# Row sums folded on GpSimd, and transposed blocks evicted three to one by ScalarE and VectorE

### What does this kernel compute?

```python
x = x + gnn0(layernorm(x), adj)      # A = adj + I; deg = row sums of A;
                                     # elu((A * deg^-1/2[:,None] * deg^-1/2[None,:]) @ x @ w)
x = x + moe0(layernorm(x))           # top 2 of 16 experts, relu, layernorm behind
x = x + gnn1(layernorm(x), adj)      # filt = tanh(adj*adj) * (adj > 0), the 350 largest of each row;
                                     # relu(filt @ (tanh(x @ W_proj + b) @ W_gcn) + b)
x = x + moe1(layernorm(x))           # top 2 of 16 experts, silu(x @ w1) * (x @ w2) @ w3
# x: 2048 x 128 f32, adj: 2048 x 2048 f32 (sparse, non-negative)
```

### What does the change do?

GpSimd adds the two halves of each row tile into a folded tile of 1,024 columns (in `xmoe`, two buffers), and ScalarE sums the folded tile. The fold, no longer the sum, frees the row tile's buffer. The scales of a group now stand in GpSimd's order behind the fold of the next group's first tile. ScalarE evicts blocks 1 to 3, VectorE block 0. The waits are renumbered to fit.

```diff
--- before.py
+++ after.py
@@ -186,7 +186,8 @@
         b1_rows = slot_flat[0:E, 0:F]
         iota_i = slot_flat[:, F:F + 2 * E + SLOTS + NT].bitcast(i32)
         hidT = hbuf[:, 2:4, :]
-        junkA = wide[:, :, :].rearrange("p a n -> p (a n)").bitcast(bf16)
+        junkA = wide[:, 0, :].bitcast(bf16).rearrange("p (t d) -> p t d", d=D)
+        folded = [xmoe[:, h * NT // 2:(h + 1) * NT // 2, 0:D] for h in range(2)]
         junkV = hbuf[:, :, :].rearrange("p a n -> p (a n)").bitcast(bf16)
 
         EC = E * C
@@ -231,6 +232,7 @@
         adjT_act = sem("adjT_act")
         deg_ready = sem("deg_ready")
         nnz_ready = sem("nnz_ready")
+        row_folded = sem("row_folded")
         xs_ready = sem("xs_ready")
         input_stats_ready = sem("input_stats_ready")
         agg_done = pair("agg_done")
@@ -359,11 +361,11 @@
             for t in range(RING, NT):
 
                 sp.wait_ge(adj_turned, (t - RING + 1) * GT)
-                sp.wait_ge(deg_ready, t - RING + 1)
+                sp.wait_ge(row_folded, t - RING + 1)
                 sp.wait_ge(nnz_ready, t - RING + 1)
                 sp.dma_start(nat[:, t % RING, :], adj[t * P:(t + 1) * P, :]).then_inc(nat_in[t % RING], 16)
             sp.wait_ge(adj_turned, NT * GT)
-            sp.wait_ge(deg_ready, NT)
+            sp.wait_ge(row_folded, NT)
             sp.wait_ge(nnz_ready, NT)
             sp.dma_start(w2_0, L0_ffn_w2.rearrange("e (h p) d -> p e h d", p=P)).then_inc(down_w_in[0], 16)
             sp.dma_start(b2_rows, L0_ffn_b2.partition_broadcast(P)).then_inc(b2_in, 16)
@@ -549,7 +551,7 @@
                 G.tensor_scalar(v, v, -1.0, None, ALU.mult).then_inc(signal, 1)
 
 
-            for g in range(NG):
+            def input_scales(g):
                 r, d, m = (a[:, g * GT:(g + 1) * GT] for a in (rstd, dis, shift))
                 pool.wait_ge(input_stats_ready, g + 1)
                 steps.inc(G.tensor_scalar(m, mv[:, g * GT:(g + 1) * GT, 1], EPS, None, ALU.add))
@@ -565,6 +567,16 @@
                 steps.inc(G.tensor_tensor(m, mv[:, g * GT:(g + 1) * GT, 0], r, ALU.mult))
                 steps.wait()
                 G.tensor_scalar(m, m, -1.0, None, ALU.mult).then_inc(xs_scale, 1)
+
+            for t in range(NT):
+                half = nat[:, t % RING, :].rearrange("p (h t d) -> p h t d", h=2, d=D)
+                pool.wait_ge(nat_in[t % RING], (t // RING + 1) * 16)
+                if t >= 2:
+                    pool.wait_ge(deg_ready, t - 1)
+                G.tensor_tensor(folded[t % 2], half[:, 0], half[:, 1], ALU.add).then_inc(row_folded, 1)
+                if t >= GT and t % GT == 0:
+                    input_scales(t // GT - 1)
+            input_scales(NG - 1)
             send_tokens(0)
 
             return_rows(0)
@@ -587,10 +599,10 @@
             more = []
 
             for t in range(NT):
-                act.wait_ge(nat_in[t % RING], (t // RING + 1) * 16)
-                nc.scalar.activation(junkA, nat[:, t % RING, :], ACT.Copy,
+                act.wait_ge(row_folded, t + 1)
+                nc.scalar.activation(junkA, folded[t % 2], ACT.Copy,
                                      accum_out=deg[:, t:t + 1]).then_inc(deg_ready, 1)
-                for q in (2, 3):
+                for q in range(1, GT):
                     act.wait_ge(adj_turned, t * GT + q + 1)
                     nc.scalar.copy(adjT[:, q * GT:(q + 1) * GT, t * P:(t + 1) * P],
                                    bank[4 + q][:, :].rearrange("p (a b) -> p a b", a=GT)).then_inc(adjT_act, 1)
@@ -814,10 +826,9 @@
 
             for t in range(NT):
                 g, r = divmod(t, RING)
-                for q in (0, 1):
-                    dve.wait_ge(adj_turned, t * GT + q + 1)
-                    V.tensor_copy(adjT[:, q * GT:(q + 1) * GT, t * P:(t + 1) * P],
-                                  bank[4 + q][:, :].rearrange("p (a b) -> p a b", a=GT)).then_inc(adjT_dve, 1)
+                dve.wait_ge(adj_turned, t * GT + 1)
+                V.tensor_copy(adjT[:, 0:GT, t * P:(t + 1) * P],
+                              bank[4][:, :].rearrange("p (a b) -> p a b", a=GT)).then_inc(adjT_dve, 1)
                 if g >= 1 and r == 0:
                     scaled_tokens(g - 1)
                 dve.wait_ge(nat_in[r], (g + 1) * 16)
@@ -1182,8 +1193,8 @@
 
             def all_in(k):
 
-                pe.wait_ge(adjT_dve, 2 * (k + 1) * RING)
-                pe.wait_ge(adjT_act, 2 * (k + 1) * RING)
+                pe.wait_ge(adjT_dve, (k + 1) * RING)
+                pe.wait_ge(adjT_act, (GT - 1) * (k + 1) * RING)
                 pe.wait_ge(xs_ready, k + 1)
 
             def turn_rows(t, q):
@@ -1192,7 +1203,10 @@
                     pe.wait_ge(nat_in[r], (t // RING + 1) * 16)
                 if t >= 1:
 
-                    pe.wait_ge(adjT_dve if q < 2 else adjT_act, 2 * (t - 1) + q % 2 + 1)
+                    if q == 0:
+                        pe.wait_ge(adjT_dve, t)
+                    else:
+                        pe.wait_ge(adjT_act, (GT - 1) * (t - 1) + q)
                 for b in range(GT):
                     last = T.transpose(bank[4 + q][:, b * P:(b + 1) * P],
                                        nat[:, r, (q * GT + b) * P:(q * GT + b + 1) * P], ident[:])
```

### What does the profiler show before the change?

The page is one execution under the profiler, slowest core; times in us unless marked ns, Lnnn a source line. Parts: engine busy times, 40 slices in busy tenths (PEclk is TensorE's granted clock), DMA queues, the critical chain, the costliest instruction groups (busy, mean ns, idle before and its releaser), DMA issues. The chain is left out here.

```text
span 453.4 us, 6819 instructions
## 1 busy us (share of the span) xinstructions
PE 305.1 (67%) x1687; PEld 222.8 (49%) x1688; DVE 277.4 (61%) x1024; ACT 195.4 (43%) x408; POOL 176.8 (39%) x225
## 2 busy tenths in 40 slices
PE   4396999999430298879201799999830099999910
PEld 4385665554220297777200344454420089989900
DVE  3999995278648166877698940018778134444417
ACT  5678673345239556777561321314310124334400
POOL 2202211005777055676604420000777526666620
PEclk9989999999955578999755599999955579999975
DMA  8886633501115455665150092000363657777535
GB/s 290 339 352 257 254 119 110 169 1 33 51 54 132 95 143 154 181 190 154 29 186 0 1 291 81 0 0 1 85 195 113 169 156 237 249 253 228 190 107 181
DMA packets 50713, 66.06 MB, mean 146 GB/s; under 512 B 7333, under 2 KB 38466, under 8 KB 48497
## 3 DMA queue, kind: packets, MB, share of 16 engines
q1 hardware_dynamic: 39888, 46.12, 33.0%
q10 hardware_dynamic: 6048, 11.01, 6.8%
q0 software_dynamic: 4736, 8.47, 5.8%
HBM read 42.93 MB, written 12.94 MB: 123 GB/s over the span
## 5 line engine op out<-in xcount | busy, mean ns | idle before, releaser
L500 POOL DMA_INDIRECT expert_out<-slot_out,early x84 | 85.1, 1013 | 69.0 <-DVE early L1020 40.5
L486 POOL DMA_INDIRECT dispatched<-xmoe,pos x64 | 63.5, 992 | 100.6 <-DVE pos L897 82.3
L1176 PE MATMUL bank<-adjT,xagg 128*128 128x512 f32 x128 | 61.3, 596 | 0.0
L1165 PE MATMUL bank<-adjT,xagg 128*128 128x512 f32 x128 | 58.8, 603 | 0.0
L1326 PE MATMUL bank<-ident,slot_in 128*128 128x128 f32 x84 | 25.5, 304 | 46.9 <-DMA slot_in<-dispatched 46.5
L1197 PE MATMUL bank<-ident,region 128*128 128x128 f32 x256 | 37.1, 294 | 17.0 <-DMA region<-in_adj_dram 13.2
L1197 PEld LDWEIGHTS bank<-ident,region 128*128 128x128 f32 x256 | 32.9, 153 | 29.5 <-issue 21.3
L1317 PE MATMUL bank<-slotT,adjT 128*128 128x128 f32 x336 | 46.4, 283 | 0.8 <-issue 0.8
L1317 PEld LDWEIGHTS bank<-slotT,adjT 128*128 128x128 f32 x336 | 42.6, 199 | 1.3 <-issue 1.2
L1018 DVE COPY slotT<-bank 128x128 f32<-128x128 f32 x84 | 24.1, 286 | 30.0 <-PE bank L1326 28.6
L1136 DVE TENSOR_TENSOR hbuf<-adjT,bank 128x256 f32<-128x256 f32 x42 | 17.7, 422 | 35.7 <-ACT adjT L745 35.7
(11 more groups left out here) (162 smaller groups left out, 499.3 us busy)
## 6 DMA issues: line engine op xcount, KB each, us to landing
region<-in_adj_dram SPq DMA_DIRECT2D x16, 1024.0 KB, 5.5
adjT<-region ACTq DMA_DIRECT2D x42, 256.0 KB
slot_in<-dispatched SPq DMA_DIRECT2D x84, 65.0 KB, 2.3
region<-in_L_ffn_w_dram SPq DMA_DIRECT2D x42, 128.0 KB, 2.3
region<-in_L_ffn_w_dram SPq DMA_DIRECT2D x2, 2048.0 KB, 11.3
dispatched<-fill_rows SPq DMA_DIRECT2D x32, 65.0 KB, 3.6
region<-expert_out SPq DMA_DIRECT2D x4, 512.0 KB, 5.6
adjT<-expert_out SPq DMA_DIRECT2D x4, 512.0 KB, 5.6
```

What stands on the lines that cost most here:

```text
L486: G.indirect_dma_start(out=dispatched, out_offset=bass.IndirectOffsetOnAxis(ap=pos[:, k, t:t + 1], axis=0), in_=xmoe[:, t, :], in_offset=N ...
L500: G.indirect_dma_start(out=expert_out, out_offset=bass.IndirectOffsetOnAxis(ap=early[:, s:s + 1], axis=0), in_=slot_out[:, h, :], in_offse ...
L1165: return [lambda j=j: T.matmul(bank[g][:], xagg[:, j, :], adjT[:, j, g * GW:(g + 1) * GW], start=(j == first), stop=(j == last)) for j in ...
L1176: last = T.matmul(bank[g][:], xagg[:, j, :], adjT[:, j, g * GW:(g + 1) * GW], start=(j == 0), stop=(j == NT - 1))
```

### How fast was the old version?

| | before |
|---|---|
| time, median of 3 runs | 454.66 us (454.21 to 458.32) |
| the profiled execution | 455.21 us, span 453.4 us |
| busy: PE, DVE, ACT, POOL | 305.1, 277.4, 195.4, 176.8 us |
| busy from 48 to 56 us: PE, DVE, ACT, POOL | 8.00, 7.81, 4.60, 3.17 of 8 us |
| busy from 80 to 90 us: PE, DVE, ACT, POOL | 10.00, 1.87, 3.25, 0.00 of 10 us |

### Faster or slower?

The kernel now needs 4.4% more time.

The changed kernel takes 475.94 us (474.56 to 477.06) against 455.23 us for the kernel before in the same comparison: a ratio of 1.0442 (95% interval 1.0382 to 1.0501), about 20 us slower. The profiled execution spans 474.5 us against 453.4 us.

The account below looks back on a forecast made before the run. VectorE was taken to pace the tiles until about 43 us, TensorE the rest. The release at 42.70 us would come near 44.5 us, shifting all behind it: 454.7 + 1.8 = 456.5 us, range 452.5 to 461 us.

Parts of the forecast that it names:

- shifted the scaling of the tokens in time: At the first group, VectorE starts scaling the tokens about 4 us later, because the scales come at 28.7 us.
- folds of 4 us: Slow case: folds of 4 us beside VectorE's reading make 19.6 us a group against TensorE's 17.3; about 462 us, chance 0.25.
- TensorE's release at 42.70 us: Only TensorE release the change can move, after waiting 1.10 us for the second group's scaled tokens; forecast near 44.5 us.
- TensorE's chain decides: From 42.70 us TensorE alternates 1.02 us products with transposes without a gap, so faster evictions matter only by moving that release.
- the late scales: First group's scales stand behind tile 4's fold: 22.9 + 2.2 + 3.6 = 28.7 us, delaying VectorE's scaling about 4 us.
- the lost evictions: VectorE loses one 0.69 us eviction a tile; over tiles 4 to 7 this gives back some 2 to 2.5 us.

### Why was the prediction wrong?

The prediction gave 456.5 us, within 1% of before; the kernel took 475.94 us against 455.23 us.

- **Main cause.** While GpSimd's folds run one behind the other, VectorE's scaling of the tokens does not get through beside them: each of its operations is held until the fold beside it ends. Four scalings that take 1.11 us alone took 7.2 us beside three folds of 2.3 to 2.4 us, at 29 and at 51 us. TensorE, which needs the scaled tokens for its products, waited 10.0 and 6.7 us for them. With one wait added, which keeps GpSimd from folding until the tokens are scaled, the kernel took 460.41 us against 457.15 us for the kernel before in the same comparison (ratio 1.0078 in place of 1.0442). By these ratios about 16.5 of 20 us came back; the two profiled spans, 474.5 and 460.5 us, differ by 14.0 us. With the scaling in the form that also writes a row sum, folds running beside it, the kernel took 461.46 us against 458.44 us.
- **The step that failed.** The prediction shifted the scaling of the tokens in time but kept its 1.11 us, and from there its whole sum; the runs showed 7.2 us in its place, twice. It looked for what GpSimd's folds could suffer beside VectorE, and made a loss of over 1% hang on folds of 4 us. The folds lasted 2.36 us; it was VectorE's operation that was held. It also took TensorE's release at 42.70 us, where it had waited 1.10 us for the second group's tokens, to be the only one that the change could move, but the longer wait, 10.0 us, arose at the first group, where TensorE had not waited for tokens before.
- **The hold itself.** At the first group a fold started at 29.29 us and the first scaling at 29.36 us, and the scaling ended 0.08 us after the fold. Four operations took 1.11 us by themselves and 7.2 us beside folds in the plain form, and 0.40 us each beside folds in the row-sum form. The count of the entries, in that form too, averaged 2.28 us with and without folds. The Trainium skill, SBUF — State Buffer, "Who interferes with whom", says that VectorE in a two-port mode and GpSimd contend for a pair of SBUF ports that they share, and that whichever issues first has the pair for its whole instruction while the other is blocked. By the same section of the Trainium skill a plain `tensor_scalar` can take such a mode, and the form that also writes its accumulator is left out of this. The traces agree with the order and with both forms; no run shows the other direction, a fold held by a scaling.
- **What held: TensorE's chain decides.** The prediction said that the faster evictions matter only as far as they bring forward TensorE's release at 42.70 us. With the evictions changed alone the kernel took 455.59 us against 457.15 us, a ratio of 0.9967 whose interval, 0.9925 to 1.0008, includes 1; the release came at 42.47 us.
- **What held in part: the late scales.** The prediction put the fold at 2.2 us and the scales at 3.6 us. They measured 2.36 us and, in the kernel after, 3.67 us (25.66 to 29.33). It let the scales cost about 4 us and the lost evictions give back 2 to 2.5 us, so that the release at 42.70 us came near 44.5 us. With the scaling no longer held, the release came at 46.55 us (row-sum form) and 47.44 us (wait added), 3.9 and 4.7 us later than before, and with the evictions changed alone only 0.2 us earlier. So the delay was about right, and no run shows the gain that was set against it. The time left over was a ratio of 1.0071 and 1.0078, some 3 to 4 us in place of the predicted 1.8 us. With the row-sum form and the scales moved ahead of the fold, the loss stayed at 1.0059; there ScalarE waited 3.26 us for the delayed fold and TensorE 2.93 us for ScalarE.
- **Not settled.** Of the 21.1 us between the two profiled spans, 3.4 us arose behind the aggregation, where nothing was changed. From the start of its last products to the end of the span, the kernel took 338.3 us before and 341.7 us after, and still 341.5 us with the row-sum form and 340.6 us with the wait added. So the held scaling does not account for it. The cause stays open; part of the distance between single profiles may be scatter.

### What carries over to other kernels?

Before work is moved to GpSimd, list VectorE's SBUF-to-SBUF operations of the plain kind that scaled the tokens here, if they will run at the same time, and price each at the length of the GpSimd operation beside it; a short operation on the critical chain may become many times longer (here 0.34 us became up to 2.39 us), though GpSimd's own work looks cheap. Such an operation can be kept apart by one wait on GpSimd, or given a form that runs beside GpSimd's work, as the one that also wrote a row sum did here; that form gave other values, so it would have to be made to fit. And a change to the load of an engine that is busy but does not release the last waiter, as VectorE's evictions here, should be priced at that release and not by its busy time.

### What did the runs show of the hardware that was not expected?

- A scaling got through at the end of each fold: with folds queued, three of four scalings were each held for one fold, and the fourth, behind the last fold, took its 0.33 us, so four of them cost about three folds (7.2 us). Beside four folds back to back, with the scales moved ahead of the next group's fold, they took 8.89 us. Three folds took 6.94 to 7.19 us, against 6.99 us with no scaling beside them. The side with the long operations lost next to nothing.
- The wait is shown as busy time. The held scalings stand in the trace as operations of up to 2.39 us, and no idle time is put down to a fold; it shows by comparison with the 0.34 us that the same shape takes elsewhere.
- TensorE's granted clock was 0.52 from 24 to 40 us, where it was busy 5.9 of 16 us, and its products behind the first wait ran at 1.91 us in place of 1.02 us, the lower of its two levels (1.2 GHz in place of 2.4 GHz). It had fallen at about 25 us in the kernel before as well, but was full again from 28 us on with TensorE at work.
